# A perceiver layer's first stage rewritten: queries two head pairs ahead, staging slots waited for by TensorE

**Profile.** How to read it: one execution, slowest core, us unless ns; L and a number is a source line. 1 busy time by engine, 2 the same in 40 slices (tenths; PEclk the granted TensorE clock), 3 DMA queues, 4 the chain that set the end, 5 groups by cost and what they waited for, 6 DMA issues and landing times.

```text
span 2391.0 us, 44126 instructions
## 1 busy us (share of the span) xinstructions
PE 2296.6 (96%) x13696; PEld 2099.4 (88%) x13696; DVE 1831.3 (77%) x3670; ACT 1546.9 (65%) x2690; POOL 1614.5 (68%) x834
## 2 busy tenths in 40 slices
PE   4968999999999999999999999999999999889999
PEld 3647999999999999999999999999999998878888
DVE  7767777777777777777777777777777777779884
ACT  4655666666667666667666666666666666555444
POOL 2006887888888888888888888888888886421111
PEclk9989999999999999999999999999999999999999
DMA  5867888888888888888888888888888887877000
GB/s 156 241 195 168 196 198 193 197 198 199 199 203 199 202 199 201 199 198 199 199 199 199 201 200 200 200 200 200 199 202 199 201 194 163 210 187 195 18 10 27
DMA packets 384766, 438.93 MB, mean 184 GB/s; under 512 B 81856, under 2 KB 355648, under 8 KB 384704
## 3 DMA queue, kind: packets, MB, share of 16 engines
q1 hardware_dynamic: 368880, 427.23, 75.4%
q10 hardware_dynamic: 15824, 10.91, 1.9%
HBM read 167.42 MB, written 52.43 MB: 92 GB/s over the span
## 4 chain that ended last, share of the span: by engine, by line
POOL 38%; PE 22%; issue 21%; SPq 4%; DVE 4%; DMA 2%; ACT 1%; POOLq 0%; ACTq 0%; DVEq 0%
POOL p_pt_lo L771 21%; PE p_scores L1461 7%; POOL p_nat L798 6%; POOL p_q_lo L783 5%; PE p_acc L1477 4%; POOL p_ct_lo L779 4%; POOL p_ct_hi L790 3%; SPq L655 3%; PE p_scores L1627 2%; PE p_cols L1614 2%; PE p_acc L1479 2%; PE p_scores L1581 2%; PE p_cols L1523 1%; DMA p_raw<-o_scratch 1%; PE p_scores L1539 1%
## 5 line engine op out<-in xcount | busy, mean ns | idle before, releaser
L771 POOL TENSOR_TENSOR p_pt_lo<-p_landed,p_pt_hi 128x768 fp32r<-128x768 f32 x504 | 991.6, 1990 | 321.6 <-ACT p_pt_hi L912 321.6
L1477 PE MATMUL p_acc<-p_nat,p_pt_hi 128*128 128x384 f32 x3024 | 887.4, 360 | 9.2 <-POOL p_pt_lo L771 7.2
L1479 PE MATMUL p_acc<-p_nat,p_pt_lo 128*128 128x192 f32 x3024 | 758.2, 251 | 0.0
L1461 PE MATMUL p_scores<-p_ct_hi,p_q_hi 128*128 128x512 f32 (+2 forms) x2048 | 705.2, 348 | 26.7 <-DVE p_ct_hi L1400 13.9
L948 ACT ACTIVATE p_prob<-p_scores,p_negmax 128x800 f32<-128x800 f32 (+1 forms) x512 | 471.5, 926 | 398.1 <-DVE p_negmax L1212 397.9
L1461 PE MATMUL p_scores<-p_ct_hi,p_q_lo 128*128 128x512 f32 (+2 forms) x2048 | 704.6, 347 | 0.0
L1477 PEld LDWEIGHTS p_acc<-p_nat,p_pt_hi 128*128 128x128 f32 x3024 | 567.5, 188 | 18.3 <-POOL p_pt_lo L771 9.0
L1479 PEld LDWEIGHTS p_acc<-p_nat,p_pt_lo 128*128 128x128 f32 x3024 | 577.0, 191 | 0.0
L912 ACT ACTIVATE p_pt_hi<-p_landed 128x768 fp32r<-128x768 f32 x504 | 398.9, 839 | 165.9 <-PE p_acc L1481 124.0
L1461 PEld LDWEIGHTS p_scores<-p_ct_hi,p_q_hi 128*128 128x128 f32 x2048 | 390.2, 191 | 72.7 <-issue 14.3
L1220 DVE STREAM_TRANSPOSE turned<-p_prob 128x1536 f32<-128x1536 f32 x256 | 452.7, 1768 | 0.0
(11 more groups left out here) (228 smaller groups left out, 3116.1 us busy)
## 6 DMA issues: line engine op xcount, KB each, us to landing
p_landed<-turned SPq DMA_DIRECT2D x2032, 104.0 KB, 2.3
resid<-in_ctx SPq DMA_DIRECT2D x128, 288.0 KB, 5.0
o_scratch<-resid SPq DMA_DIRECT2D x256, 96.0 KB, 2.7
qk_scratch<-p_out_a SPq DMA_DIRECT2D x16, 1024.0 KB, 4.6
p_stage<-qk_scratch SPq DMA_DIRECT2D x31, 512.0 KB, 3.9
p_stage<-qk_scratch SPq DMA_DIRECT2D x62, 256.0 KB, 4.3
p_stage<-in_ctxT SPq DMA_DIRECT2D x31, 401.0 KB, 4.6
p_stage<-in_ctxT SPq DMA_DIRECT2D x62, 200.5 KB, 5.6
```

The lines of the kernel that those rows point to most:

```text
L771: nc.gpsimd.tensor_tensor(pt_lo[:, t0:t1, :, :], by_tile(slot, t0, t1), bits(pt_hi[:, t0:t1, :, :]), ALU.subtract).then_inc(pt_lo_done, 1)
L1461: last = nc.tensor.matmul(scores[:, S0 + lo:S0 + hi], w, x, start=m == 0, stop=m == len(terms) - 1)
L1477: nc.tensor.matmul(acc[k % 2][:, 0:2 * DC], pt_hi[:, t, :, :].rearrange("p i x -> p (i x)"), x[:, t, :], start=t == 0, stop=False, skip_gr ...
L1479: nc.tensor.matmul(acc[k % 2][:, 0:DC], pt_lo[:, t, :, :].rearrange("p i x -> p (i x)"), x[:, t, 0:DC], start=False, stop=False, skip_grou ...
```

**Old kernel.**

| | us |
|---|---|
| median of 3 runs | 2390.58 |
| lowest to highest | 2389.76 to 2395.09 |
| profiled execution's own time | 2392.82 |
| its span | 2391.0 |
| TensorE (PE) busy | 2296.6 (96%) |
| VectorE (DVE) busy | 1831.3 (77%) |
| ScalarE (ACT) busy | 1546.9 (65%) |
| GpSimd (POOL) busy | 1614.5 (68%) |

**Task.**

```python
# x: 32 x 64 x 256 (queries), ctx: 32 x 1601 x 192, 16 heads of 64, all float32
x = x + cross_attention(layernorm(x), ctx)    # q @ w_q, softmax(q k^T / 8) v, @ w_out + b_out
x = x + time_mix(layernorm(x))                # key, value, receptance; decaying scan; @ Wo + bo
x = x + relu(layernorm(x) @ w1 + b1) @ w2 + b2
```

**Patch.** The two blocks become one, `whole_layer`. Tokens and weights are loaded and prepared in pieces, the tokens of a later chunk during an earlier one. Three PSUM banks hold queries, and TensorE makes them two pairs ahead. Each of four staging slots holds one pair, stored in runs of 512 bytes; TensorE, not the evacuating engines, waits until a slot's store has landed. The first batch's context, queries and rows are converted by ScalarE and GpSimd within the stage. The buffers lie in places that the attention uses later. All 32 steps are unrolled, and VectorE's later loop follows them with no empty instructions ahead of it. The body of the passes over batches is unchanged.

```diff
-    write_queries(nc, e["x"], e["w_q"], e["wkT"], e["qk_dram"], e["ctx_in"], e["ctxT_in"], shared, turned)
-    assert nc.sbuf_base <= turned_at
-    attend_and_finish(nc, e["ctx_in"], e["ctxT_in"], e["qk_dram"], e["o_dram"], turned, turned_at, channels, squares, bo, w1, b1_cols, w2, b2,
+    whole_layer(nc, e["w_q"], e["wkT"], e["ctx_in"], e["ctxT_in"], e["qk_dram"], e["o_dram"], turned, turned_at, channels, squares, bo, w1, b1_cols, w2, b2,
                       resid, out, e["w_kv"], e["w_out"], e["b_out"], e["x"])
...
-    NSTG = 4
-    PPB = HP // NSTG
...
-        staged = [(sb(f"out_a{i}", [P, CB, PPB * 2, NQ]), sb(f"out_b{i}", [DCB, CB, PPB * 2, NQ])) for i in range(NSTG)]
...
-        def evacuate(eng, scalar, c, j, first):
-            i, jj = divmod(j, PPB)
-            buf_a, buf_b = staged[i]
-            for r in range(2):
-                eng.wait_ge(qk_ready, c * NH + (2 * j + r + 1))
-                if not first and jj == 0 and r == 0:
-                    eng.wait_ge(stored[i], c * 32)
-                block_a = (r == 0) == scalar
-                dst = (buf_a if block_a else buf_b)[:, :, 2 * jj + r, :]
-                src = (ap if block_a else bp)[r][:, :].rearrange("p (b q) -> p b q", q=NQ)
-                if scalar:
-                    nc.scalar.activation(dst, src, ACT.Copy).then_inc(evac_act, 1)
-                else:
-                    nc.vector.tensor_copy(dst, src).then_inc(evac_dve, 1)
...
+    SLOTS, QPS = 4, 3
...
+        staged = [(put(f"out_a{i}", [P, CB, 2, NQ]), put(f"out_b{i}", [DCB, CB, 2, NQ])) for i in range(SLOTS)]
...
+        xp, qp = scores[:, 0:512], [scores[:, (1 + i) * 512:(2 + i) * 512] for i in range(QPS)]
+        ap, bp = acc, [cols[i][0:DCB, :] for i in range(2)]
...
+            def store_queries(g):
+                c, j = divmod(g, HP)
+                sp.wait_ge(evac_act, 2 * g + 2)
+                sp.wait_ge(evac_dve, 2 * g + 2)
+                for buf, rows in zip(staged[g % SLOTS], (slice(0, P), slice(P, DC))):
+                    dst = qk_dram[c * CB:(c + 1) * CB, rows, j * 2 * NQ:(j + 1) * 2 * NQ].rearrange("b c n -> c b n")
+                    sp.dma_start(dst, buf[:, :, :, :].rearrange("p b h q -> p b (h q)")).then_inc(qk_stored[g % SLOTS], 16)
...
+            load_tokens(0)
+            load_query_weights(0)
+            load_key_weights(0)
+            load_query_weights(1)
+            for i in range(1, WKP):
+                load_key_weights(i)
+            for c in range(1, NC):
+                load_tokens(c)
+            sp.wait_ge(zeroed, 1)
+            sp.dma_start(first_a[:, 0:NKV], ctxT_in[0, 0:P, :]).then_inc(first_a_in, 16)
+            for half in (slice(0, DCB), slice(DCB, P)):
+                sp.dma_start(first_b[half, 0:NKV], ctxT_in[0, P:DC, :]).then_inc(first_b_in, 16)
+            sp.dma_start(first_odd, odd_key(ctx_in, 0)).then_inc(first_odd_in, 16)
...
+            for g in range(GP):
+                store_queries(g)
+                if g == HP + 1:
+                    for done in qk_stored:
+                        sp.wait_ge(done, 2 * 32)
+                    sp.dma_start(first_q[:, 0, :], qk_dram[0, 0:P, :]).then_inc(first_q_in, 16)
+                    for half in (slice(0, DCB), slice(DCB, P)):
+                        sp.dma_start(first_q[half, 1, :], qk_dram[0, P:DC, :]).then_inc(first_q_in, 16)
+                if g == HP:
+                    sp.wait_ge(padded, 1)
+                    for h in range(2):
+                        load_ct_a(1, h, stage[:, h, :])
+                if g == (NC - 1) * HP - HP // 4:
+                    sp.wait_ge(xp_ready, NC * KB)
+                    for dst, src in raw_pieces(raw, ctx_in, 0):
+                        sp.dma_start(dst, src).then_inc(first_raw_in, 16)
+            for done in qk_stored:
+                sp.wait_ge(done, GP // SLOTS * 32)
             passes(sp, body)
...
+            query_weights_lo(0); key_weights_lo(0); query_weights_lo(1)
+            key_weights_lo(1); x_normalised(1); key_weights_lo(2); key_weights_lo(3)
...
+            x_normalised(2)
+            for h in range(2):
+                first_context_lo(h)
+            x_normalised(3)
+            for k in range(KB):
+                first_queries_lo(k)
+            for h in range(2):
+                first_rows_lo(h)
...
+            def stack_high(g):
+                act.wait_ge(q_ready, g + 1)
+                if g >= 2:
+                    act.wait_ge(qk_ready, 2 * (g - 1))
+                q, to = qp[g % QPS], stack[g % 2]
+                nc.scalar.activation(to[0:DH, 0, :], q[0:DH, :], ACT.Copy, scale=SCALE).then_inc(stack_hi, 1)
+                nc.scalar.activation(to[DH:P, 1, :], q[DH:P, :], ACT.Copy, scale=SCALE).then_inc(stack_hi, 1)
...
+            x_roots(0); query_weights(0); key_weights(0); x_hi(0); x_hi(1); query_weights(1); x_roots(1)
+            for g in range(GP):
+                c, j = divmod(g, HP)
+                stack_high(g)
+                if g > 0:
+                    evacuate_act(g - 1)
+                if c == 0 and j in (0, 1, 2):
+                    key_weights(j + 1)
+                if c + 2 < NC and j == 6:
+                    x_roots(c + 2)
+                if c + 1 < NC and j in (3, 4):
+                    x_hi(KB * (c + 1) + j - 3)
+                if c == 1 and j in (0, 1):
+                    first_context(0, j)
+                if c == 1 and j in (6, 7):
+                    first_context(1, j - 6)
+                if c == 2 and j in (6, 7):
+                    first_queries(j - 6)
+                if c == NC - 1 and j in (2, 4):
+                    first_rows((j - 2) // 2)
+            evacuate_act(GP - 1)
+            act.wait_ge(first_odd_in, 16)
+            nc.scalar.activation(odd_row[:, 0, :], first_odd, ACT.Copy).then_inc(odd_copied, 1)
...
+            x_statistics(0, range(CTT)); x_inverse(0); x_normalised(0); x_lo(0); x_lo(1); x_statistics(1, range(CTT))
+            for g in range(GP):
+                c, j = divmod(g, HP)
+                stack_low(g)
+                if g == 0:
+                    x_inverse(1)
+                else:
+                    evacuate_dve(g - 1)
+                if c + 2 < NC and 2 <= j < 6:
+                    x_statistics(c + 2, (j - 2,))
+                if c + 2 < NC and j == 7:
+                    x_inverse(c + 2)
+                if c + 1 < NC and j in (3, 4):
+                    x_lo(KB * (c + 1) + j - 3)
+            evacuate_dve(GP - 1)
...
-            lower = slice(DCB, P)
-            for h, (lo, hi) in enumerate(CHALF):
-                dve.wait_ge(ct_a_hi_done, h + 1)
-                nc.vector.tensor_tensor(ct_lo[0][:, lo:hi], first_a[:, lo:hi], bits(ct_hi[0][:, 0, lo:hi]), ALU.subtract).then_inc(ct_a_done, 1)
...
+            def queries(g):
+                c, j = divmod(g, HP)
+                if c == 0 and j in (0, HP // 2):
+                    pe.wait_ge(wq_lo_done, 1 if j == 0 else 2)
+                if j == 0:
+                    pe.wait_ge(xp_lo, (c + 1) * KB)
+                if g >= QPS:
+                    pe.wait_ge(stack_lo, 2 * (g - QPS + 1))
+                cols_of = slice(c % 2 * CT, (c % 2 + 1) * CT)
+                terms = [(w, xv, k) for k in range(KB) for w, xv in ((wq_hi, xT_hi), (wq_lo, xT_hi), (wq_hi, xT_lo))]
+                for n, (w, xv, k) in enumerate(terms):
+                    last = nc.tensor.matmul(qp[g % QPS], w[:, k, j * P:(j + 1) * P], xv[:, k, cols_of], start=n == 0, stop=n == len(terms) - 1)
+                last.then_inc(q_ready, 1)
+            def with_keys(g):
+                c, j = divmod(g, HP)
+                if c == 0 and j % 2 == 0:
+                    pe.wait_ge(wk_lo_done, j // 2 + 1)
+                if g >= SLOTS:
+                    pe.wait_ge(qk_stored[g % SLOTS], g // SLOTS * 32)
+                for r in range(2):
+                    h, q = 2 * j + r, stack[g % 2][:, r, :]
+                    pe.wait_ge(stack_lo, 2 * g + r + 1)
+                    if g > 0:
+                        pe.wait_ge(evac_act, 2 * (g - 1) + r + 1)
+                        pe.wait_ge(evac_dve, 2 * (g - 1) + r + 1)
+                    for n, w in enumerate((wks_hi, wks_lo)):
+                        nc.tensor.matmul(ap[r][:, :], w[:, h, 0:P], q, start=n == 0, stop=n == 1)
+                    for n, w in enumerate((wks_hi, wks_lo)):
+                        last = nc.tensor.matmul(bp[r][:, :], w[:, h, P:DC], q, start=n == 0, stop=n == 1)
+                    last.then_inc(qk_ready, 1)
+            x_turned(0); x_turned(1); queries(0); queries(1)
+            for g in range(GP):
+                c, j = divmod(g, HP)
+                if c + 1 < NC and j in (3, 4):
+                    x_turned(KB * (c + 1) + j - 3)
+                if g + 2 < GP:
+                    queries(g + 2)
+                with_keys(g)
```

(168 more changed lines are left out.)

277 lines of the change are left out of this document (35 added, 242 removed).

**After the run.** The kernel now needs 1.6% less time.

The changed kernel took 2354.15 us, the median of four runs (2352.82 to 2356.74), beside 2392.48 us for the kernel before in the same comparison: a ratio of 0.9841, 95% interval 0.9824 to 0.9858. That is 38.3 us less, faster clear of the measurement's uncertainty. The profiled executions differ by 40.0 us of span.

What follows compares the result with a forecast made beforehand. TensorE, the busiest engine, was taken as the bound: 16 + 109 + 2 us plus 4 us of stalls put scores at 131 us, 33 us earlier, all on the path, giving 2357 us, range 2342 to 2376.

Steps and rivals of the forecast that it cites:

- The start: Before TensorE's first query product: four tiles normalised first, 2.9 us instead of 11.60; first product at 15 to 16 us, from 33.20.
- The pause between the stages: Last product of the stage to first score product: 13.9 us, to go because the first batch is converted inside the stage.
- The stage itself: The 32 head pairs on TensorE, 117.3 us before: about 8 us less, some 109 us with the transposes.
- Making queries two pairs ahead: TensorE's first stage: hides the wait for the split of a pair, about 8 us less.
- the slow clock: Start of TensorE's first stage: 2 us added in the sum.
- stalls on staging slots: First stage: estimated at 4 us, taking the sum from 127 to 131.
- the forecast's sum: Time to the first scores: 16 + 109 + 2 is 127, with 4 us of stalls 131; scores 33 us earlier.
- a floor of products at full clock: First stage on TensorE: 32 pairs of 14 matmuls at 0.234 us each, 105 us, with transposes some 109 us.
- The DMA: Stage's stores, 2.75 us a pair: at 1.4 times per byte 3.85 us exceed TensorE's 3.28, gain falls to some 15 us.
- The reason given in the forecast for the slower side: Stage's stores: 512-byte runs double time per byte, 5.5 us a pair, scores at about 192 us, 2418 us; slower: chance 0.06.

**Why the prediction was right, and where it was off.**

**The main cause.** The kernel is 38.3 us faster because TensorE, which has almost no idle time later, starts its first stage earlier and goes on to the attention without a pause. Undone alone, the early start cost 14.3 us: with all sixteen token tiles loaded and normalised before the first product, and VectorE's loop moved by empty instructions to a place where it loses nothing, the kernel took 2368.43 us. Undone alone, the conversion of the first batch within the stage cost 19.6 us (2373.71 us). Together these are 33.9 of the 38.3 us, if the two add up, which no kernel tested.

**The start: mechanism right, 2 to 3 us too good.** The first query product was forecast at 15 to 16 us; it came at 18.02, 15.2 us earlier than before. Two terms were mis-sized. Normalising all sixteen tiles had taken 11.60 us, so the four that now come first were priced at 11.60 / 4 = 2.9 us; their row shows 4.89 us. The division took the sixteen tiles for equal. They were not: in the kernel before, fifteen took about 0.41 us each and one took 6.76 us, from 22.51 us on, while GpSimd split the key weights from 22.36 us for 6.76 us. In the changed kernel two of the four took 2.43 and 1.88 us beside GpSimd's weight splits of 2.44 and 1.84 us, the others 0.41 and 0.40 us. So a good part of the late start before was not the number of tiles but VectorE standing beside one long GpSimd operation, which the change cut into pieces. The other term is what follows: two transpositions, their splits and copies go one after another through one PSUM bank, from 12.90 to 18.02 us, which the estimate had not listed. Against that the first tokens had landed at 4.89 us instead of 9.20.

**The pause between the stages: right.** It was read as 13.9 us on TensorE's path and forecast to vanish; the score product now follows without idle time. Put back, the pause was 16.05 us, 10.04 of them ScalarE's wait for the last stores.

**The stage itself: the step that failed.** Making queries two pairs ahead was to hide about 8 us of waiting, which would bring the stage from 117.3 to 109 us; with 2 us for the slow clock and 4 us for stalls on staging slots the forecast's sum left 115 us. It took 116.4 us. The 8 us were the difference between 117.3 us and a floor of products at full clock, and not all of it was waiting that a query product could fill: the idle time ahead of TensorE's key products was 5.3 us in the kernel before, in pieces of 0.3 to 0.4 us at every second pair and 1.1 us at the end. The changed kernel has 4.8 us of idle time in its place. Of these 2.7 us come at one place, where ScalarE waits for the first batch's rows in front of the next split; with the rows not converted there a slot wait of 1.28 us stayed, after SyncE had issued the loads of the rows for 5.25 us ahead of the next stores. And twenty products ran at the lower clock, each 0.2 us longer: twelve at the start, where the kernel before had nine, and eight after that wait. With queries one pair ahead the kernel took 2355.85 us, 1.7 us more, with runs that overlap those of the changed kernel: this step is worth 1.7 us or less than the noise, not 8 us.

**The DMA: named, smaller than feared.** The forecast feared that runs of 512 bytes cost 1.4 times as much per byte as runs of 1,024, with a gain of some 15 us left. By its own terms such a stage would take 32 times 3.85 us from 16 us on and end near 139 us, which leaves some 25 us; the 15 does not come out of them. The factor was 1.07: 261 GB/s at a share of 0.98 is 266 GB/s at full use from 40 to 120 us, other transfers included, after 286 in the kernel before. Runs of 4,096 bytes in place of 512 took the rate to 324 GB/s, 1.2 times as much, and took 3.2 us from the kernel. The stores fill the DMA engines (share 0.98 from 40 to 120 us, 0.77 before), but the slots came free in time except for 0.62 us at one pair and the wait after the rows' load.

**What made up for it: not forecast, and so in part luck.** The forecast let scores start 33 us earlier (at 131 us instead of 164.4) and took that for the whole; they started 30.0 us earlier, at 134.4: 2.0 us of the difference come from the start and 1.4 from the stage. The kernel still gained 38.3 us, so some 8 us came from behind the stage, where the forecast had nothing: a shortfall of 3.4 us and a larger gain that was not foreseen partly cancel in its total. Two things stand there. First, from the first score product to the first turned weights the kernel before took 10.53 us and the changed one 7.12: VectorE no longer splits the first batch's rows in front of the first maximum (4.53 us in one piece where the conversion was put back behind the stage, and the distance was 10.52 us there). Second, 5.7 us appeared between the last passes and the end of the profiled executions. There TensorE waited 4.27 and 2.80 us for the split of the stored attention values in the kernel before, at most 2.04 us in the changed one. No kernel was run for this part. From step 232 to the end the changed kernel took 506.8 us and the six kernels made from it, which have the same instructions there, 507.4 to 511.1; the kernel before took 512.4 us in its one profiled execution. So most of the 5.7 us can be the spread between executions, and its cause stays open.

**A risk that the forecast did not see.** The change moves VectorE's loop over the passes from instruction 392 to 414 of its stream. At 414 nothing happens: a pass takes the same 117.3 us as before, and step 24 and step 232 of the 256 steps of the passes are 34.2 and 34.3 us earlier. Twelve empty instructions more, at 426, made VectorE stand still for some 4.7 us at each return of the loop, fetched 65 more packets of instructions, and turned the kernel to 2401.91 us, slower than before. The reason given in the forecast for the slower side, stores at twice the time per byte, was the wrong one to fear.

**What to carry to other kernels.**

Where one engine bounds the whole kernel, look first at when it gets its first work and at the pauses between its stages: idle time there comes off the total nearly one for one, while small waits inside a stage that is almost full give little. A large load that an in-order engine must convert in the middle of a stage needs its own slack, or it stops everything behind it. Before dividing a row's time by its count, look at its shortest and longest instruction: one of sixteen can hold most of it. After any edit ahead of a long loop, compare the instruction packets of the page and the time of one pass before crediting or blaming the edit: a change that is good by itself can lose more to the loop's place than it gained.

**What the runs showed of the hardware.**

The place of a loop in an engine's instruction stream can be worth 48 us. A loop of 283 instructions on VectorE that begins at 392, 414, 422 or 458 runs its 14 passes with 28 to 31 packets on queue 14 in the whole kernel; at 426, in two different kernels, there are 95, 0.78 MB of them instead of 0.25. The threshold between 422 and 426 is an observation from these programs; nothing else was tried.
The loss was not the same at each return: the profiled execution with the twelve empty instructions took from 2.0 to 5.9 us more for a pass, and that kernel's ten runs spread over 25 us, the changed kernel's four over 4.

VectorE stood while GpSimd ran. One normalisation of a tile, 0.41 us elsewhere, took 6.76 us in the kernel before beside a GpSimd split of 6.76 us, and 2.43 and 1.88 us in the changed kernel beside splits of 2.44 and 1.84 us.

Issuing took longer where the DMA engines were full. From 76.56 us on SyncE spent 1.45 and 1.71 us on issuing the two stores of a pair in the changed kernel, close to the 3.3 us that TensorE needs for a pair. In the kernel before, stores of twice the size took 0.38 and 0.60 us, and with runs of 4,096 bytes the two of a pair took 0.34 and 0.47 us.

The clock fell within the stage: after 2.69 us of TensorE's idle time eight products started 0.42 to 0.43 us apart instead of 0.23. With a wait of 1.52 us at the same place, in the kernel that stored in runs of 4,096 bytes, none did.
